# Graph attention on one core: the sigmoid pass gated by the row maxima of the unit before, inverse row sums spread by TensorE

**Profile.** How to read it: one execution, slowest core, us unless ns; L and a number is a source line. 1 busy time by engine, 2 the same in 40 slices (tenths; PEclk the granted TensorE clock), 3 DMA queues, 4 the chain that set the end, 5 groups by cost and what they waited for, 6 DMA issues and landing times.

```text
span 807.5 us, 18667 instructions
## 1 busy us (share of the span) xinstructions
PE 717.2 (89%) x7078; PEld 628.0 (78%) x7078; DVE 615.4 (76%) x1026; ACT 442.4 (55%) x565; POOL 217.3 (27%) x197
## 2 busy tenths in 40 slices
PE   6999999999999749977888877778899899999995
PEld 5888888888888648766677766667777699999984
DVE  6959887888788589999999999999995733434345
ACT  3533434343434679988788888888863601111122
POOL 1500010101000266855554555554540000000000
PEclk8999999999999969999999999999999999999998
DMA  7005343535351427756666656666637599999912
GB/s 260 1 1 209 137 177 130 182 130 182 123 188 73 162 103 281 299 231 256 240 260 260 257 241 252 242 255 260 260 157 287 235 424 425 425 426 428 428 50 105
DMA packets 30645, 182.47 MB, mean 226 GB/s; under 512 B 3600, under 2 KB 9104, under 8 KB 9104
## 3 DMA queue, kind: packets, MB, share of 16 engines
q1 hardware_dynamic: 30608, 181.95, 57.1%
HBM read 100.15 MB, written 81.79 MB: 225 GB/s over the span
## 4 chain that ended last, share of the span: by engine, by line
PE 52%; issue 27%; DVE 14%; ACT 3%; POOL 2%; DVEq 1%; DMA 1%; SPq 0%; POOLq 0%; ACTq 0%
PE banks L789 11%; PE banks L890 9%; PE banks L762 8%; PE banks L877 7%; DVE att L1213 7%; PE banks L771 3%; DVE eb L1205 3%; PE bank L762 3%; PE banks L741 2%; ACT eb L602 1%; PE bank L877 1%; PE banks L942 1%; PE banks L744 1%; PE banks L805 1%; POOL eb L475 1%
## 5 line engine op out<-in xcount | busy, mean ns | idle before, releaser
L1205 DVE CUSTOM_DVE_ANT_0 eb<-eb,adjt 128x2048 f32<-128x2048 f32 x64 | 176.6, 2759 | 15.9 <-POOL eb L475 15.1
L877 PE MATMUL banks<-ident,eb 128*128 128x128 f32 x768 | 102.5, 286 | 51.5 <-DVE att L1213 51.4
L475 POOL TENSOR_SCALAR eb<-eb 128x2048 f32<-128x2048 f32 x64 | 130.2, 2034 | 31.2 <-ACT eb L602 31.2
L877 PEld LDWEIGHTS banks<-ident,eb 128*128 128x128 f32 x768 | 87.7, 145 | 63.7 <-DVE att L1213 63.5
L602 ACT ACTIVATE eb<-f2b,fcur 128x2048 f32<-128x2048 f32 x64 | 127.6, 1997 | 15.3 <-PE banks L877 15.1
L890 PE MATMUL banks<-att,xw 128*64 128x128 f32 x2048 | 132.8, 285 | 0.0
L607 ACT ACTIVATE eb<-eb,hneg 128x2048 f32<-128x2048 f32 x64 | 128.0, 2001 | 6.7 <-POOL hneg L479 6.7
L890 PEld LDWEIGHTS banks<-att,xw 128*64 128x64 f32 x2048 | 117.5, 143 | 11.6 <-issue 10.8
L1213 DVE COPY att<-banks 128x1536 f32<-128x1536 f32 x64 | 111.9, 1749 | 4.4 <-PE banks L877 4.4
L789 PE MATMUL banks<-vhl,att_hl 128*128 128x512 f32 (+1 forms) x512 | 101.5, 345 | 0.0
L547 ACT ACTIVATE att_hl<-banks 128x512 fp32r<-128x512 f32 x64 | 38.4, 599 | 101.3 <-PE banks L771 100.1
(11 more groups left out here) (147 smaller groups left out, 951.1 us busy)
## 6 DMA issues: line engine op xcount, KB each, us to landing
att_dram<-att SPq DMA_DIRECT2D x60, 1024.0 KB, 3.9
ring<-att_dram SPq DMA_DIRECT2D x30, 2048.0 KB, 17.4
adjt<-in_adj SPq DMA_DIRECT2D x16, 1024.0 KB, 6.7
adjm_dram<-msk SPq DMA_DIRECT2D x16, 1024.0 KB, 4.8
adjt<-adjm_dram SPq DMA_DIRECT2D x16, 1024.0 KB, 6.4
x_sb<-in_x SPq DMA_DIRECT2D x4, 512.0 KB, 7.1
out<-ob SPq DMA_DIRECT2D x8, 256.0 KB, 3.0
wqkv<-in_wqT SPq DMA_DIRECT2D x1, 256.0 KB, 3.8
```

Of the source, the lines that this page charges most:

```text
L475: pool.tensor_scalar(eb[:, h], eb[:, h], ABOVE_ONE, 0.5, ALU.add, ALU.mult).then_inc(sig_ready, 1)
L877: last = pe.transpose(bank[n][:, t * P:(t + 1) * P], eb[:, h, j * P:(j + 1) * P], ident[:])
L1205: dve.tensor_tensor_reduce(eb[:, h], eb[:, h], adjt[:, b], 1.0, -3.0e38, ALU.mult, ALU.max, hmax[:, b, h:h + 1]).then_inc(hmax_ready, 1)
```

**Old kernel.**

| what | value |
| --- | --- |
| time, median of 3 runs | 807.24 us (805.57 to 808.63) |
| span of the profiled execution | 807.5 us |
| busy share of the span: TensorE, VectorE, ScalarE, GpSimd | 89%, 76%, 55%, 27% |
| VectorE, row maximum (L1205), x64 | 176.6 us busy, 2759 ns each, 15.9 us idle before |
| VectorE, copy of three banks (L1213), x64 | 111.9 us busy, 1749 ns each |
| GpSimd, sigmoid pass (L475), x64 | 130.2 us busy, 2034 ns each |
| ScalarE, tanh (L602) and exp (L607), x64 each | 127.6 and 128.0 us busy |
| TensorE, transposes (L877) into banks 1 to 3 | 102.5 us busy, 51.5 us idle before, nearly all released by the copy L1213 |

**Computes.**

```python
h = relu(layernorm(x));  x = x + softmax(q @ k.T / 16 + 2 * adj) @ v          # first layer, 2048 x 2048
h = relu(layernorm(x));  Xw[h] = h[:, head h] @ W[h]                           # second layer, 4 heads of 64
f1, f2 = Xw[h] @ V[h, 0], Xw[h] @ V[h, 1]
sig = sigmoid(f1[:, None] + f2[None, :])
att = softmax(where(adj != 0, adj * sig, -inf), axis=-1)   # both patterns are adj, so their mean is this
Xc = concat(att[h] @ Xw[h]);  Xn = batchnorm(Xc)
emb = batchnorm(elu(Xn @ Wm.T + bm) + Xn)
Y = elu(concat(att[h] @ emb[h] @ W[h].T));  out = x + batchnorm(elu(Y @ Wd.T + bd) + Y)
```

**Change tried.** GpSimd's sigmoid pass of a unit also waits for the row maximum of the unit before it. The factor 1/2 of the tanh's argument goes into the weight columns that make f1 and f2, and VectorE's `bias` goes. The inverse row sum stays a 128 x 4 value made by VectorE, and four matmuls with a broadcast left operand spread it, where GpSimd spread it to 128 x 256 and TensorE transposed it twice. VectorE's scaling and statistics of a tile stand later and apart, and the statistics take two tiles at once. The rest of the diff removes the tiles and semaphores that this frees.

```diff
@@ -462,16 +458,11 @@
                 pool.wait_ge(ln2_veps, k - 1)
                 rstd_row()
 
-            def spread_inverse(i):
-                pool.wait_ge(hval_ready, i + 1)
-                wait(pool, rbT_filled, KC * i)
-                pool.wait_ge(hrec_ready, i + 1)
-                pool.tensor_tensor(hinv[:], hval[:].unsqueeze(2).broadcast_to([P, H, E]),
-                                   hrec[:].unsqueeze(2).broadcast_to([P, H, E]), ALU.mult
-                                   ).then_inc(hinv_ready, 1)
-
-            def sigmoid(i, h):
+            def sigmoid(i, h, after):
+
                 wait_apart(pool, tanh_ready, H * i + h + 1)
+                if after:
+                    wait_apart(pool, hmax_ready, H * i + h)
                 pool.tensor_scalar(eb[:, h], eb[:, h], ABOVE_ONE, 0.5, ALU.add, ALU.mult).then_inc(sig_ready, 1)
 
             def negate_max(i, b, h):
@@ -481,13 +472,11 @@
 
             def tile_d(i, b, first=False):
                 for h in range(H):
-                    sigmoid(i, h)
+                    sigmoid(i, h, not (first and h == 0))
                     if h > 0:
                         negate_max(i, b, h - 1)
                     elif not first:
                         negate_max(i - 1, 1 - b, H - 1)
-                    if h == 2 and not first:
-                        spread_inverse(i - 1)
 
             tile_d(0, 0, first=True)
             with pool.Fori(1, T - 1, 2) as i:
@@ -495,7 +484,6 @@
                 tile_d(i + 1, 0)
             tile_d(T - 1, 1)
             negate_max(T - 1, 1, H - 1)
-            spread_inverse(T - 1)
 
             for n in range(3):
                 pool.wait_ge(bn_ve, n + 1)
@@ -594,13 +582,10 @@
             copy_f2(F2_ACT[7])
 
 
-            def tanh(i, b, h):
-                if h == 0:
-                    act.wait_ge(fcur_ready, i + 1)
-
+            def tanh(i, h):
                 wait(act, eT_filled, 2 * (H * (i - 1) + h + 1))
-                act.activation(eb[:, h], f2b[:, h], ACT.Tanh, bias=fcur[:, b, h:h + 1], scale=0.5
-                               ).then_inc(tanh_ready, 1)
+                f1 = fnat[:, tile_row(i), 2 * h:2 * h + 1].rearrange("p o k -> p (o k)")
+                act.activation(eb[:, h], f2b[:, h], ACT.Tanh, bias=f1).then_inc(tanh_ready, 1)
 
             def exp(i, b, h):
                 act.wait_ge(hneg_ready, H * i + h + 1)
@@ -618,16 +603,16 @@
 
                 for copied, parts in ((f2_act, F2_ACT), (f2_dve, F2_DVE)):
                     wait(act, copied, max([m + 1 for m, n in enumerate(parts) if F2_PARTS[n][0] == h], default=0))
-                tanh(0, 0, h)
+                tanh(0, h)
 
             def tile_d(i, b, first=False, last=False):
                 for h in range(H):
                     if h < 2 and first:
                         tanh_first(h + 2)
                     elif h < 2:
-                        tanh(i, b, h + 2)
+                        tanh(i, h + 2)
                     elif not last:
-                        tanh(i + 1, 1 - b, h - 2)
+                        tanh(i + 1, h - 2)
                     if h > 0:
                         copy_eT(i, h - 1)
                     elif not first:
@@ -896,9 +881,11 @@
             def spread_rinv(i, b):
                 pe.wait_ge(hinv_ready, i + 1)
                 for c in range(KC):
-                    pe.transpose(bank[4 + KC * b + c][:, P:2 * P],
-                                 hinv[:, 2 * c:2 * c + 2].rearrange("p h e -> p (h e)"), ident[:]
-                                 ).then_inc(rbT_filled, 1)
+                    for m in range(2):
+                        h = 2 * c + m
+                        last = pe.matmul(bank[4 + KC * b + c][m * E:(m + 1) * E, P:2 * P],
+                                         hinv[:, h:h + 1].broadcast_to([P, E]), ident[:])
+                    last.then_inc(rbT_filled, 1)
 
             def tile_d(i, b, first=False):
 
@@ -1086,8 +1073,8 @@
                     normalise_rows(g + 2)
             dve.wait_ge(heads_in, 16 * 3 * H)
             dve.wait_ge(wv_done, 1)
-            dve.tensor_copy(wx[:, :, P:P + 4], bank[7][:, 0:4 * KC].rearrange("p (c k) -> p c k", c=KC)
-                            ).then_inc(wx_ready, 1)
+            dve.tensor_scalar(wx[:, :, P:P + 4], bank[7][:, 0:4 * KC].rearrange("p (c k) -> p c k", c=KC),
+                              0.5, None, ALU.mult).then_inc(wx_ready, 1)
 
             dve.wait_ge(bv_added, NCH)
 
@@ -1185,13 +1172,6 @@
             tile_b(T + 1, 1, scored=False, attended=False)
 
 
-            def bias(i, b):
-                wait(dve, tanh_ready, H * (i - 1))
-                f1 = fnat[:, tile_row(i)].rearrange("p o (h k) -> p (o h) k", k=2)[:, :, 0]
-                dve.tensor_scalar(fcur[:, b], f1, 0.5, None, ALU.mult).then_inc(fcur_ready, 1)
-
-            dve.wait_ge(xw_copied, 2)
-            bias(0, 0)
             for n in F2_DVE:
                 h, g = F2_PARTS[n]
                 dve.wait_ge(f2_filled, n + 1)
@@ -1215,9 +1195,11 @@
 
             def row_inverse(i, b):
                 dve.wait_ge(exp_ready, H * (i + 1))
-                wait(dve, hinv_ready, i)
-                dve.tensor_scalar(hval[:], hmax[:, b], ROW_FLOOR, None, ALU.is_gt).then_inc(hval_ready, 1)
                 dve.reciprocal(hrec[:], hsum[:, b]).then_inc(hrec_ready, 1)
+                wait(dve, rbT_filled, KC * i)
+                dve.wait_ge(hrec_ready, i + 1)
+                dve.scalar_tensor_tensor(hinv[:], hmax[:, b], ROW_FLOOR, hrec[:], ALU.is_gt, ALU.mult
+                                         ).then_inc(hinv_ready, 1)
 
             def copy_rb(i, b):
                 dve.wait_ge(rbT_filled, KC * (i + 1))
@@ -1231,34 +1213,34 @@
                                   rb[:, :, tile_cols(i)], ALU.mult).then_inc(xc_ready, 1)
 
             def stats_xc(i):
+
+                wait_apart(dve, xc_ready, i + 1)
                 for c in range(KC):
-                    wait_apart(dve, xc_ready, i + 1)
-                    dve.bn_stats(bnst[:, c, tile_row(i)].rearrange("p o s -> p (o s)"),
-                                 xc[:, c, tile_cols(i)]).then_inc(xc_stats, 1)
-
-            def tile_d(i, b, first=False, last=False):
+                    dve.bn_stats(bnst[:, c].rearrange("p t s -> p (t s)")[:, bass.ds(tile_no(i - 1) * 3, 6)],
+                                 xc[:, c, bass.ds(tile_no(i - 1) * P, 2 * P)]).then_inc(xc_stats, 1)
+
+            def tile_d(i, b, first=False, second=False, last=False):
                 for h in range(H):
                     ahead = (i, b, h + 1) if h + 1 < H else (i + 1, 1 - b, 0)
-                    more = h + 1 < H or not last
-                    if h == 0 and not last:
-                        bias(i + 1, 1 - b)
-                    if more:
+                    if h + 1 < H or not last:
                         head_max(*ahead)
-                    if h == 3 and not first:
-                        copy_rb(i - 1, 1 - b)
                     if h > 0:
                         copy_eT(i, h - 1)
                     elif not first:
                         copy_eT(i - 1, H - 1)
+                    if h == 0 and not first:
                         row_inverse(i - 1, 1 - b)
-                if not first:
-                    scale_xc(i - 1, 1 - b)
-                    stats_xc(i - 1)
+                    if h == 1 and not (first or second):
+                        scale_xc(i - 2, b)
+                    if h == 2 and b == 1 and not second:
+                        stats_xc(i - 2)
+                    if h == 3 and not first:
+                        copy_rb(i - 1, 1 - b)
 
             dve.wait_ge(xw_copied, 2 * T)
             head_max(0, 0, 0)
             tile_d(0, 0, first=True)
-            tile_d(1, 1)
+            tile_d(1, 1, second=True)
             tile_d(2, 0)
             with dve.Fori(3, T - 1, 2) as i:
                 tile_d(i, 1)
@@ -1266,6 +1248,7 @@
             tile_d(T - 1, 1, last=True)
             copy_eT(T - 1, H - 1)
             row_inverse(T - 1, 1)
+            scale_xc(T - 2, 0)
             copy_rb(T - 1, 1)
             scale_xc(T - 1, 1)
             stats_xc(T - 1)
@@ -1292,8 +1275,8 @@
                                       ALU.add).then_inc(done, 1)
 
 
-            dve.wait_ge(xc_stats, KC * T)
-            bn_affine(0, T, ENC_G, ENC_B)
+            dve.wait_ge(xc_stats, KC * T // 2)
+            bn_affine(0, T // 2, ENC_G, ENC_B)
             affine0(xc, xn0_ready)
 
             def stats_hb(n):
```

More of the change, by code:

```diff
@@ L85, in build @@
         rstd2 = small("rstd2", [P, 1])
-        fcur = small("fcur", [P, 2, H])
         hmax = small("hmax", [P, 2, H])
@@ L89, in build @@
         hsum = small("hsum", [P, 2, H])
-        hval = small("hval", [P, H])
         hrec = small("hrec", [P, H])
-        hinv = small("hinv", [P, H, E])
+        hinv = small("hinv", [P, H])
         bnst = small("bnst", [P, KC, T, 6])
@@ L204, in build @@
         adjm_in = [sem(f"adjm_in{b}") for b in range(2)]
```

(2 more changed lines are left out.)

**Estimate beforehand.** VectorE together with GpSimd was taken to bind the attention-row stage; 58 periods falling from 5.13 to 4.66 us gain 27 us, other stages staying, for 780 us, between 771 and 793.

**Effect.** Run time went down by 4.1%.

The changed kernel takes 773.39 us (median of 4, 771.3 to 774.9), beside 806.53 us before (median of 4): the ratio is 0.9588, with a 95% interval of 0.9567 to 0.9609. That is 33 us faster.

A forecast was written before the change was run, and what follows sets the result against it.

The forecast's parts named there:

- the overlap is paid almost one for one, and the copy does not suffer: Attention-row stage: row maximum takes 2.29 us alone, 4.00 beside a 1.91 us sigmoid, 2.81 on average; VectorE's copy stays 1.75.
- after the change the sigmoid runs beside the copy, and the loop is 4.60 us: VectorE and GpSimd, per unit: maximum 2.29 us, hand-over 0.2, sigmoid 1.91, hand-over 0.2; the copy fits beside the sigmoid.
- the gain is 58 x (5.13 - 4.66), brought by the loop that the gate sets: Attention-row stage: over 58 periods a unit falls from 5.13 to 4.66 us, gaining 27 us; other stages stay.
- VectorE's small operations fit in the rest: VectorE in the new loop: small operations of about 0.4 us in each unit fit in the time left over.
- GpSimd loses 2.50 us a tile to the spreading: GpSimd before the change: spreading the inverse takes 2.50 us a tile, the sigmoid comes late and VectorE waits 0.85 us.
- The way to a slower kernel, a loop of 5.3 us by transposes and the later exp: TensorE and VectorE: late exp delays transposes; transposes, copy, next transposes loop at 5.3 us a unit, 817 us; slower: 0.04.

**Why the prediction was right in the time and wrong in the cause.**

The prediction was 780 us, between 771 and 793, and faster with a chance of 0.92; the kernel took 773.39 us.

**The main cause.** The gain comes from VectorE's small operations. In the kernel before, the scaling of a tile, its statistics and the pass that halved f1 into `fcur` stood in one piece between two row maxima; the change drops the last and sets the others apart, and setting them apart is the larger part of what is gained. With VectorE's part of the change alone, in the kernel before, the kernel took 774.46 us (806.49 before), against 773.39 with everything. With that placement undone in the kernel that has all but the gate, it took 783.73 us at best, against 763.46. The larger part works by the order in which two passes start. VectorE's row maximum and GpSimd's sigmoid each go over 128 x 2048 elements in SBUF, and when they overlap, the one that starts second waits nearly until the first is done: a row maximum that began 0.13 us behind a sigmoid lasted 3.92 us and not 2.29, and a sigmoid that began 0.33 us behind a row maximum lasted 3.74 us and not 1.90. When GpSimd is second it pays from its idle time; when VectorE is second its copy comes late, and with it the transposes. The piece made VectorE late once a tile: from there the lateness passes through the copy, the transposes, the tanh and the sigmoid, and in the kernel with the new spreading alone that sigmoid started 0.19 us ahead of a row maximum two units later, which lasted 3.84 us.

With VectorE's part alone the period of a unit fell from 5.13 to 4.53 us over the same 58 units, and the mean row maximum from 2.78 to 2.42: 0.36 of the 0.60 us. Beside the new spreading the same part took the period from 4.90 to 4.35 us: the row maxima give 0.19 of the 0.55 us, and the pass that made `fcur`, lengthened from 0.16 to 0.93 us beside sigmoids, 0.21. The rest is in the gaps and the other small operations of the piece. In the kernel before, the two long row maxima of a tile (4.00 us at 455.42 and 2.84 at 461.01) stand behind GpSimd's spreading, in the third and fourth unit after the piece:

```profile
445.59 1.10 DVE L1191 TENSOR_SCALAR fcur<-fnat 128x4 f32 x1
446.59 2.28 DVE L1205 CUSTOM_DVE_ANT_0 eb<-eb,adjt 128x2048 f32<-128x2048 f32 x1
...
461.01 2.84 DVE L1205 CUSTOM_DVE_ANT_0 eb<-eb,adjt 128x2048 f32<-128x2048 f32 x1
```

That they go with the piece is shown by the runs and not step by step by this trace: with the spreading kept and the piece gone, 4 of the 64 row maxima last 3.3 us or more, and not 14; with the spreading gone and the piece kept, it is 9.

The Trainium skill, "SBUF — State Buffer", section "Who interferes with whom", says "Issue order, not op shape, decides who blocks", and that a VectorE instruction with two SBUF inputs contends with a GpSimd instruction that reads SBUF. These traces agree in both orders, by the 3.92 and 3.74 us above; VectorE's copy out of PSUM kept its 1.75 us beside every sigmoid.

**Step: the overlap is paid almost one for one, and the copy does not suffer. Right for one of the two orders.** It was read from 4.00 us beside a sigmoid of 1.91, and the copies after the change last 1.75 us. But it took for granted that VectorE pays; when the row maximum starts first, GpSimd does, and VectorE loses nothing. This the prediction did not have.

**Step: after the change the sigmoid runs beside the copy, and the loop is 4.60 us. Right.** The loop measured 4.58 us in the middle of the stage and 4.56 over the 58 periods. The forecast added 0.06 us for the other engines, which it did not need. It stood at 4.66 and not 4.56 us: 58 x 0.10 = 6 us, nearly all of the way from 780 to 773. Lengthening the loop by GpSimd's negation of 0.21 us made the period 4.86 us and the time 791.34, so this loop does set the time with the gate.

**Step: the gain is 58 x (5.13 - 4.66), brought by the loop that the gate sets. Wrong.** The step took the whole difference of the two periods as the worth of the new loop, and so gave the gate the credit for all that the diff did. Taken out of the changed kernel, the gate gave 763.46 us: it costs 10 us there. Without it all row maxima but the first stay at 2.27 to 2.29 us and the period is 4.35 us, with ScalarE busy 100.00 us of 100. The gate buys the good order with two hand-overs, and it closes a loop that is 0.2 us longer than what ScalarE needs. Only where the order is bad does it help: alone in the kernel before it took 12 us off, to 794.18.

**Step: VectorE's small operations fit in the rest. Right after the change, and the miss was not to ask where they stood before.** With the gate alone the unit behind the old piece had a period of 6.07 us and not 4.58. Neither the row maximum nor the sigmoid is lengthened in that kernel, so there the piece costs by its own length. The prediction's sum had no term for that piece.

**Step: GpSimd loses 2.50 us a tile to the spreading. Right, and worth about 11 us.** With the spreading moved from GpSimd to TensorE and nothing else changed, the kernel took 794.48 us, from 806.16; on top of VectorE's part the same change gave 763.46 from 774.46.

**The way to a slower kernel, a loop of 5.3 us by transposes and the later exp: it did not come.** The period was 4.56 us with transposes and copy in it. Moving the negation ahead of the sigmoid, so that exp could start earlier, made the kernel 18 us slower. The negated maximum stood behind a sigmoid in the program before too; it is the gate that makes it come later.

**The clock does not explain it.** The granted clock in the stage rose from 0.97 to 1.00 (353 to 553 us, of 2.4 GHz), but with the gate alone it was 1.00 as well, and that kernel took 794.18 us; with VectorE's moves alone it was 0.98 at 774.46. With the new spreading alone it was 0.92 there, and twelve transposes behind the late copy took 1.97 us, against 1.53 with VectorE's part alone; what that clock adds to those 794.48 us was not tried.

Without the gate the two other parts hardly touch each other: VectorE's part is worth 32 us in the kernel before and 31 us beside the new spreading, and the spreading 12 and 11 us. The gate takes 12 us off where neither is there and adds 10 where both are. What is open is how the 32 us divide between the placement (at least 19 us, measured in the kernel with the new spreading) and the dropped `fcur` pass. The 2.4 us by which the profiled execution was shorter behind the last row maximum were not looked into.

**What to carry to other kernels.**

When two engines block each other, ask which of them starts second, and let it be the one with idle time. Look first for what makes the busy engine late, such as small operations in one piece: spreading them over the units and dropping one was worth 32 us, and a wait that enforces the order was worth 12 us where the order was bad and cost 10 where it was already good. A diff of several parts gives no part its worth; price each part against the kernel that has all the others.

**What the runs showed of the hardware.**

An overlap that blocks need not cost time: with VectorE's moves alone the sigmoid passes averaged 2.78 us and GpSimd was busy 82% of the time from 353 to 553 us, and the kernel was as fast as the gated one with passes of 1.90 us.

The hand-overs are longer inside the program's loop. In the changed kernel VectorE's first twelve units are written out and its loop over tiles begins behind them (GpSimd's begins after four units); the periods are 4.39 to 4.54 us in VectorE's first twelve units, 4.57 to 4.60 in its loop, and 4.39 again in the last three, behind it. These lines of the trace after are from VectorE's part that is written out: 2.50 us from the row maximum to the sigmoid (2.49 in the loop), then 1.93 us to the next row maximum (2.09 in the loop).

```profile
304.56 2.29 DVE L1185 CUSTOM_DVE_ANT_0 eb<-eb,adjt 128x2048 f32<-128x2048 f32 x1 [0.45 <-POOL eb L466]
...
308.99 2.29 DVE L1185 CUSTOM_DVE_ANT_0 eb<-eb,adjt 128x2048 f32<-128x2048 f32 x1
...
307.06 1.90 POOL L466 TENSOR_SCALAR eb<-eb 128x2048 f32<-128x2048 f32 x1 [2.35 <-DVE hmax L1185]
```

The loop differs in that the counts its waits compare with depend on the loop's index; that this is the cause was not tried.
